# Cross-attention and mixture of experts on one core: the spreading of the softmax reciprocals, the place of the projection and of the sums, and the first rows

## What was changed

The reciprocals of the first three batches are stored to HBM and read back by DMA onto all partitions of their heads; VectorE multiplies them in place, all four groups in the third unit of the batch that follows. In these batches `spread` is gone. The sums of a batch's last two units stand behind the second scores, ahead of the values; the output projection stands behind the second scores too. The weighed values have five places for groups where there were eight pairs. The last unit's two rounds are no longer added by GpSimd: TensorE sums both halves. In the feed-forward part the last batch's sums, reciprocals, spreading and projection, and the second routing, come a block or more earlier. At the start the first context is loaded in two halves from two queues, its rows are turned as they are normalised, twice, so that ScalarE and VectorE read a copy each, and ScalarE writes the rounded part at once.

```diff
 SPREAD_AT = (4, 5)
-PROJECT_AT = 6
-ROUTE_AT = (10, 11, 16)
+PROJECT_AT = 5
+ROUTE_AT = (9, 10, 16)
...
-        o_sb = sb("o_sb", [P, PAIRS, NQ])
+        o_sb = sb("o_sb", [P, 2 * O_GROUPS, NQ])
+        recips = nc.dram_tensor("recips", [B - 1, HEADS, NQ], F32, kind="Internal").ap()
         o_scaled = sb("o_scaled", [P, PAIRS, NQ])
...
+        def o_rows(n):
+
+            at = 2 * (n % O_GROUPS)
+            return flat(o_sb[:, at:at + 2, :])
...
-            sp.dma_start(c_rows[:, 0:KT, :], ctx_in[0].rearrange("(t p) d -> p t d", p=P)).then_inc(in_ctx0, 16)
+            def spread_reciprocals(b):
+
+                heads = recips[b].rearrange("(g j) q -> j g q", j=GH)
+                sp.wait_ge(recip_done, b + 1)
+                for j in range(GH):
+                    sp.dma_start(heads[j], recip[32 * j:32 * j + G, :]).then_inc(recip_stored, 16)
+                sp.wait_ge(recip_stored, (b + 1) * GH * 16)
+                after(sp, y_done, b)
+                pairs = recips[b].rearrange("(p o) q -> o p q", o=2)
+                for odd in range(2):
+                    sp.dma_start(o_scaled[DH * odd:DH * odd + DH, :, :],
+                                 pairs[odd].partition_broadcast(DH)).then_inc(recip_spread, 16)
+
+            sp.dma_start(c_rows[:, 0:KT // 2, :], ctx_in[0, 0:NK // 2].rearrange("(t p) d -> p t d", p=P)).then_inc(in_ctx0, 16)
...
             sp.dma_start(w_ffn_raw[:], w1_t).then_inc(in_up, 16)
+            spread_reciprocals(0)
             sp.wait_ge(w12_lo_done, 2)
             sp.dma_start(w_ffn_raw[:], w2_t).then_inc(in_down, 16)
+            spread_reciprocals(1)
 
             sp.wait_ge(split_done, 2 * B)
             sp.wait_ge(c_hi_done, B)
             sp.dma_start(exp_raw, consts[:, C_EXP:C_EXP + E * P]).then_inc(in_exp, 16)
+            spread_reciprocals(2)
...
-                pe.wait_ge(split_done, 2)
+                pe.wait_ge(split_done, 1)
...
-                pe.wait_ge(ksum_done, n + 1)
-                for j in range(GH):
-                    ins = mm(bank(SUM_B)[32 * j:32 * j + 32, 0:NQ], sel_sum[:, g, :], key_sum[:, n % 3, j, :],
-                             start=(g == 0), stop=(g == G - 1))
+                if n < UNITS - 1:
+                    pe.wait_ge(ksum_done, n + 1)
+                    parts = [key_sum[:, n % 3, :, :]]
+                else:
+
+                    pe.wait_ge(half_done, 2 * UNITS)
+                    parts = [half_sum[:, r, :, :] for r in range(2)]
+                for i, part in enumerate(parts):
+                    for j in range(GH):
+                        ins = mm(bank(SUM_B)[32 * j:32 * j + 32, 0:NQ], sel_sum[:, g, :], part[:, j, :],
+                                 start=(g == 0), stop=(g == G - 1 and i == len(parts) - 1))
                 ins.then_inc(sums_done, 1)
 
-            def spread(b, k, banks=SPREAD_B):
+            def spread(k):
 
                 if k == 0:
                     pe.wait_ge(sel_done, 1)
-                    pe.wait_ge(recip_done, b + 1)
-                again = [j for j in range(k) if banks[j] == banks[k]]
+                    pe.wait_ge(recip_done, B)
+                again = [j for j in range(k) if SPREAD_LAST_B[j] == SPREAD_LAST_B[k]]
                 if again:
-                    pe.wait_ge(scaled_done, b * 4 + again[-1] + 1)
+                    pe.wait_ge(scaled_done, (B - 1) * 4 + again[-1] + 1)
                 for pair in (2 * k, 2 * k + 1):
-                    dst = bank(banks[k])[:, (pair % 2) * NQ:(pair % 2) * NQ + NQ]
+                    dst = bank(SPREAD_LAST_B[k])[:, (pair % 2) * NQ:(pair % 2) * NQ + NQ]
                     ins = mm(dst, sel_head[:, pair, :], recip_parts[:], start=True, stop=True)
                 ins.then_inc(spread_done, 1)
...
                 if n:
                     weigh(n - 1)
-                if s == 1 and b:
-                    spread(b - 1, 0)
+                scores(n, 1)
                 if s == 3 and b:
                     project(b - 1)
-                scores(n, 1)
+                if s == 0 and b:
+                    sums(n - 2)
+                    sums(n - 1)
...
                     route(0, 2)
-                if s in (1, 2) and b:
-                    spread(b - 1, s)
                 if n == 0:
                     pe.wait_ge(q_done, 2)
                     queries(2)
                 if n + 1 < UNITS:
                     values(n + 1, 0)
                     values(n + 1, 1)
-                if s == 0 and b:
-                    sums(n - 2)
-                    sums(n - 1)
...
-                if s == 2 and b:
-                    spread(b - 1, 3)
                 if s == 3:
                     sums(n - 3)
                     sums(n - 2)
...
+            for t in range(KT):
+                pe.wait_ge(norm0_done, t + 1)
+
+                turn(bank(0)[:, t * P:], [c_rows[:, t, :]])
+                ins = turn(bank(2)[:, t * P:], [c_rows[:, t, :]])
+            ins.then_inc(turned0, 1)
+            pe.wait_ge(norm0_done, KT + QT)
+            turn(bank(1), [x_rows[:, t, :] for t in range(QT)])
+            turn(bank(3), [x_rows[:, t, :] for t in range(QT)]).then_inc(turned0, 1)
...
             up(0)
             up(1)
             weigh(UNITS - 1)
+            sums(UNITS - 2)
+            sums(UNITS - 1)
...
+                if n == SPREAD_AT[0]:
+                    for i in (0, 1, 2):
+                        spread(i)
                 if n >= LAG:
                     down(n - LAG)
-                if n == 2:
-                    sums(UNITS - 2)
-                    sums(UNITS - 1)
                 if n == FT + 1:
                     spread_weights(E)
-                if n in SPREAD_AT:
-                    for k in (0, 1, 2) if n == SPREAD_AT[0] else (3,):
-                        spread(B - 1, k, SPREAD_LAST_B)
+                if n == SPREAD_AT[1]:
+                    spread(3)
...
                 act.wait_ge(pv_done, 2 * n + 2)
-                after(act, scaled_done, (b - 1) * 4 + g + 1)
+                after(act, scaled_done, n - O_GROUPS + 1)
                 if n == 0:
                     act.wait_ge(sel_done, 1)
-                copy(flat(o_sb[:, 2 * g:2 * g + 2, :]), bank(PV_B)).then_inc(pv_taken, 1)
+                copy(o_rows(n), bank(PV_B)).then_inc(pv_taken, 1)
...
+                late = n == UNITS - 2 or s == 3 and b
+                if late:
                     exps(n, 1, 1)
                 if n + 1 < UNITS:
                     values_out(n + 1, 0)
                     values_out(n + 1, 1)
-                if n != UNITS - 2:
+                if not late:
                     exps(n, 1, 1)
...
+            nc.scalar.dma_start(c_rows[:, KT // 2:KT, :], ctx_in[0, NK // 2:].rearrange("(t p) d -> p t d", p=P)
+                                ).then_inc(in_ctx0_more, 16)
...
-            affine_rows(cT_all[:, 0, :], bank(0), 2).then_inc(affine0, 1)
-            act.wait_ge(affine0, 1)
-            context_hi(0)
+            affine_rows(c_parts[:, 0, 0, :], bank(0), 2).then_inc(c_hi_done, 1)
+            act.wait_ge(turned0, 2)
+            affine_rows(x_parts[:, 0, 0, :], bank(1)[:, 0:NQ], 0).then_inc(x_hi_done, 1)
...
+            def first_rows():
+
+                dve.wait_ge(in_first, 32)
+                dve.wait_ge(turned0, 1)
+                chain.put(v.tensor_scalar(cT_all[:, 0, :], bank(2), vec_sb[:, 2:3], vec_sb[:, 3:4], ALU.mult, ALU.add))
+                dve.wait_ge(turned0, 2)
+                chain.put(v.tensor_scalar(xT_all[:, 0, :], bank(3)[:, 0:NQ], vec_sb[:, 0:1], vec_sb[:, 1:2], ALU.mult,
+                                          ALU.add))
+                chain.wait()
+                dve.wait_ge(c_hi_done, 1)
+                v.tensor_tensor(c_parts[:, 0, 1, :], cT_all[:, 0, :], c_parts[:, 0, 0, :].bitcast(F32),
+                                ALU.subtract).then_inc(split_done, 1)
                 dve.wait_ge(x_hi_done, 1)
                 v.tensor_tensor(x_parts[:, 0, 1, :], xT_all[:, 0, :], x_parts[:, 0, 0, :].bitcast(F32),
-                                ALU.subtract).then_inc(split_done, 1)
-
-            def first_context_lo():
-                dve.wait_ge(c_hi_done, 1)
-                v.tensor_tensor(c_parts[:, 0, 1, :], cT_all[:, 0, :], c_parts[:, 0, 0, :].bitcast(F32),
                                 ALU.subtract).then_inc(split_done, 1)
...
             def reciprocals(b):
                 dve.wait_ge(sums_done, b * G + G)
                 sums_in = bank(SUM_B)[:, 0:NQ]
+                if b < B - 1:
+                    after(dve, recip_stored, b * GH * 16)
+                    v.reciprocal(recip[:], sums_in).then_inc(recip_done, 1)
+                    return
                 chain.link(v.reciprocal(sums_in, sums_in))
-                after(dve, spread_done, b * 4)
                 chain.link(v.tensor_copy(recip_hi[:], sums_in))
                 v.scalar_tensor_tensor(recip_parts[:], recip_hi[:].bitcast(F32), minus, sums_in, ALU.mult,
```

(85 more changed lines are left out.)

## The program it belongs to

```python
x = x + xattn(layernorm(x), ctx)
x = x + ffn(layernorm(x))

def xattn(latents, context):
    lat, ctx = layer_norm(latents, g_lat, b_lat), layer_norm(context, g_ctx, b_ctx)
    q = heads(lat @ Wq)
    k, v = heads(ctx @ Wkv)
    k = apply_rope(k, cos, sin)
    attn = softmax(clip(q @ k.T * DHEAD ** -0.5, -11, 11))
    return merge(attn @ v) @ Wo + bo

def ffn(x):
    top_logits, top_idx = top_k(x @ router_w.T, 2)
    combine = scatter(softmax(top_logits), top_idx)
    hmid = gelu(einsum('th,efh->etf', x, w1) + b1)
    y = einsum('etf,ehf->eth', hmid, w2) + b2
    return einsum('eth,te->th', y, combine)
```

## Baseline

| | |
|---|---|
| median of 3 runs | 288.61 us (288.52 to 290.0) |
| the profiled execution's own time | 288.38 us |
| its span, first to last instruction | 286.6 us |
| mean granted TensorE clock | 0.997 |
| TensorE (PE) busy | 274.0 us, 96% |
| VectorE (DVE) busy | 204.8 us, 71% |
| GpSimd (POOL) busy | 199.4 us, 70% |
| ScalarE (ACT) busy | 163.9 us, 57% |

### One profiled run, no edit

How to read it: one execution, slowest core, us unless ns; L and a number is a source line. 1 busy time by engine, 2 the same in 40 slices (tenths; PEclk the granted TensorE clock), 3 DMA queues, 4 the chain that set the end, 5 groups by cost and what they waited for, 6 DMA issues and landing times.

```text
span 286.6 us, 6326 instructions
## 1 busy us (share of the span) xinstructions
PE 274.0 (96%) x2517; PEld 210.5 (73%) x2517; DVE 204.8 (71%) x362; ACT 163.9 (57%) x246; POOL 199.4 (70%) x153
## 2 busy tenths in 40 slices
PE   6798899999999999999999999999999999969994
PEld 6686677677777878676777877776886598858882
DVE  5899774968679493956996664899767577865543
ACT  1756976546566843554565156545526472867872
POOL 2357989879759574896596847729675874867882
PEclk9999999999999999999999999999999999999998
DMA  6990000000000000420000000000000000000101
GB/s 201 340 303 0 2 2 1 2 0 2 2 1 2 0 2 0 150 75 0 3 2 0 2 0 2 2 0 2 0 3 0 2 1 0 3 0 1 39 0 37
DMA packets 7613, 8.52 MB, mean 30 GB/s; under 512 B 912, under 2 KB 6432, under 8 KB 7328
## 3 DMA queue, kind: packets, MB, share of 16 engines
q1 hardware_dynamic: 7584, 8.12, 9.0%
HBM read 7.59 MB, written 0.52 MB: 28 GB/s over the span
## 4 chain that ended last, share of the span: by engine, by line
PE 49%; POOL 25%; issue 13%; DVE 5%; ACT 4%; DMA 1%; POOLq 1%; DVEq 0%; ACTq 0%
PE ps L474 14%; PE ps L493 13%; POOL w_split L1359 11%; POOL half_sum L1280 8%; PE ps L393 6%; PE ps L395 5%; PE ps L394 5%; POOL key_sum L1288 5%; PE ps L528 3%; PE ps L507 2%; POOL rstd L1270 2%; PE ps L399 1%; PE ps L521 1%; ACT e_buf L776 1%; DMA cT_all<-ctx_in 1%
## 5 line engine op out<-in xcount | busy, mean ns | idle before, releaser
L1280 POOL TENSOR_TENSOR half_sum<-e_buf 128x512 f32<-128x512 f32 x64 | 89.1, 1414 | 51.3 <-DVE e_buf L1002 51.1
L776 ACT ACTIVATE e_buf<-ps 128x1024 f32<-128x1024 f32 x64 | 63.8, 1027 | 64.2 <-PE ps L474 64.2
L1002 DVE TENSOR_SCALAR e_buf<-e_buf 128x1024 f32<-128x1024 f32 x64 | 60.7, 972 | 30.0 <-ACT e_buf L776 30.0
L474 PE MATMUL ps<-q_sb,k_rot 32*128 32x256 f32 x1024 | 64.5, 387 | 0.8 <-DVE k_rot L1201 0.8
L493 PE MATMUL ps<-e_buf,v_sb 128*64 128x256 f32 x512 | 58.8, 382 | 0.1
L474 PEld LDWEIGHTS ps<-q_sb,k_rot 32*128 32x128 f32 x1024 | 49.3, 184 | 12.7 <-issue 7.6
L493 PEld LDWEIGHTS ps<-e_buf,v_sb 128*64 128x64 f32 x512 | 35.8, 137 | 21.3 <-issue 5.5
L1359 POOL TENSOR_TENSOR w_split<-e_buf,w_split 128x512 fp32r<-128x512 f32 x31 | 39.7, 1293 | 11.5 <-ACT w_split L903 11.2
L1288 POOL TENSOR_TENSOR key_sum<-half_sum 128x512 f32<-128x512 f32 x32 | 44.5, 1411 | 1.3
L1214 DVE TENSOR_TENSOR e_buf<-e_buf,ps 128x512 f32<-128x512 f32 x32 | 21.5, 685 | 18.0 <-ACT e_buf L897 11.6
L897 ACT ACTIVATE e_buf<-ps,b_sb 128x512 f32<-128x512 f32 x32 | 21.9, 688 | 8.2 <-PE ps L395 8.2
(11 more groups left out here) (136 smaller groups left out, 475.8 us busy)
## 6 DMA issues: line engine op xcount, KB each, us to landing
w_ffn_raw<-w_t SPq DMA_DIRECT2D x2, 1024.0 KB, 5.2
cT_all<-ctx_in SPq DMA_DIRECT2D x1, 768.0 KB, 8.5
e_buf<-wk SPq DMA_DIRECT2D x1, 512.0 KB, 4.4
e_buf<-wq SPq DMA_DIRECT2D x1, 512.0 KB, 5.2
e_buf<-wv SPq DMA_DIRECT2D x1, 512.0 KB, 6.6
o_sb<-consts SPq DMA_DIRECT2D x1, 512.0 KB
wo_sb<-wo SPq DMA_DIRECT2D x1, 512.0 KB
cT_all<-consts SPq DMA_DIRECT2D x1, 512.0 KB, 3.5
```

The lines of the kernel that those rows point to most:

```text
L474: ins = mm(bank(h)[:, (kt % 2) * NQ:(kt % 2 + 1) * NQ], k_rot[rows, n % 2, half, kt * P:(kt + 1) * P], q_sb[rows, n % 2, half, :], start=( ...
L776: nc.scalar.activation(e_at(n, r)[:, 2 * i:2 * i + 2, :, :].rearrange("p h k q -> p (h k q)"), flat(ps[i][:, :, :]), ACT.Exp, scale=SCALE) ...
L1002: v.tensor_scalar(e, e, E_MIN, E_MAX, ALU.max, ALU.min).then_inc(clip_done, 1)
L1280: ins = nc.gpsimd.tensor_tensor(half_sum[:, r, heads, :], e[:, heads, 0, :], e[:, heads, 1, :], ALU.add)
```

## Expected

The prediction took TensorE to bound the kernel where most of the change acts, so matmul time removed comes off the end. Gains less 0.5 us of costs summed to 6.4 us, giving 282.2 us, range 279.8 to 285.5.

## Timing with the edit

New time over old: 1.0151, so slower.

The changed kernel takes 293.6 us (median of 4 runs, 293.36 to 294.15) beside 289.31 us (288.52 to 290.08) for the kernel before: ratio 1.0151, 95% interval 1.0112 to 1.0191. Executions of one kernel differ with the mean granted clock: of 23 of the kernel before, eleven at 0.997 or 1.000 took 288.22 to 288.56 us and twelve at 0.991 to 0.994 took 289.88 to 290.1 us.

A forecast was written before the change was run, and what follows sets the result against it.

The forecast's parts named there:

- the sum: Whole kernel: gains of 3.4, 0.6, 2.0, 0.5 and 0.4 us less 0.5 us, together 6.4 us.
- Spreads and switches: Attention, three batches: spreading matmuls leave TensorE, 1.15 us per batch, 3.4 us; moved sums save one switch each, 0.6 us.
- The first rows: Kernel start: one ScalarE pass less, first keys wait less, one VectorE pass more; TensorE's 0.4 us wait goes.
- The start of the feed-forward part: Last sums no longer wait for 2.54 us of GpSimd additions; TensorE can use perhaps 0.5 us.
- tighter waits and four matmuls more: Last projection, a block earlier, may wait for scaling; sums of two halves add four matmuls: 0.5 us cost.
- The second routing: Feed-forward part: TensorE waits 2.4 us for routing weights; their arithmetic comes over one block earlier, gaining 2 us.
- The rival named, a late broadcast: Reciprocals' broadcast takes three times a 5.2 us load, VectorE stalls three times some 3 us: about 291 us; slower 0.05.

## Afterwards

### Why the prediction was wrong

The forecast was 282.2 us, 2% faster, and the kernel became 1.5% slower (293.6 us).

**The main cause: one VectorE instruction in the last unit of the attention.** The change moves the third batch's residual, 0.41 us, behind the last clip (the residual is VectorE's addition of the projected result to `x`). The sums of the last batch write the bank that this residual reads, and in the last unit the experts' parts and two clips stand ahead of it, some 4 us of VectorE's work, of which about 2.1 us is two instructions held up beside GpSimd's additions. TensorE sat idle for 4.2 us before the sums and then ran in part at the lower clock, 0.68 and 0.75 granted in the two windows of 3 us that follow. From the weighing in that unit to the last weighing a lead of 3.4 us over the kernel before became a lag of 2.1 us. With that residual alone put ahead of the experts' parts the kernel took 288.05 us, 5.5 us less by the ratios. With only the late projection and residual of the last unit put into the kernel before, that kernel became 1.1% slower, with a wait of 3.4 us at the same place.

**The step that failed:** the sum had no term for the residual; this move was put at nothing, without a reason. The premise of the sum, that TensorE bounds the kernel so that matmul time taken out comes off the end, held until the last unit, where TensorE waited for VectorE. In the two batches before, the same order costs nothing: between projection and sums TensorE has the projections of values, queries and keys of coming units, 3.9 us of them in each, and VectorE reaches the residual within 0.6 us of the projection's end. The last unit has none of these projections, so nothing covers the wait. The prediction names no operation of the last unit but GpSimd's additions.

**Spreads and switches: right.** 1.35 us was forecast for a batch (1.15 us for the spreads, 0.2 us for the switch); the opening scores of the third batch came 1.58 us earlier where those of the second came 0.34 us earlier, 1.24 us for a batch. In all 3.4 us had been gained when the last unit began its weighing.

**The first rows: right.** Of 0.4 us forecast, 0.34 us stood at the opening of the second batch.

**The start of the feed-forward part: wrong, the second cause.** A gain of 0.5 us, for sums that no longer wait for GpSimd's additions, less 0.5 us for tighter waits and four matmuls more was forecast. By the trace 3.7 us go there: the lag behind the kernel before grows from 2.1 to 5.8 us. The sums, now ahead of the spreading of the experts' weights, delay the first block's weighting, for which TensorE waits 0.48 us through ScalarE; the reciprocals, 1.76 us and two short operations, stand before the second block's weighting, for which it waits 1.04 us; and the granted clock is 0.50 in the window that follows (232 to 234 us). With the order of the whole feed-forward part put back, the changed kernel took 291.33 us, 0.7% of the time before less, and in its trace the lag stays at about 2 us from the last weighing to the end; on top of the early residual the same edit brought 0.4% more by the ratios (0.9959 to 0.9921, whose intervals just overlap; the executions at a mean clock of 1.000 do not, with 287.35 to 287.46 us and 285.51 to 286.35 us). What each of the moves in it costs alone was not measured.

**The second routing: mis-sized.** 2.0 us of the 2.4 us wait were to go; by the trace 0.7 us do (the lag falls from 5.8 to 5.1 us). The weights do come in time, but the small operations that make them now run on VectorE in one piece, from 254.0 to 257.1 us (two of them, on 4 columns, take 0.77 and 1.11 us beside GpSimd's remainder, L1401, where the first routing's took 0.17 and 0.16 us), with the next block's weighting (L1256) behind them, and the wait returns through ScalarE as 1.6 us. The timeline of the changed kernel shows the passage: the routing's small operations on VectorE, the weighting after them, ScalarE's idle time, and TensorE's.

```profile
255.01 1.11 DVE L1124 TENSOR_TENSOR top<-top 128x4 f32<-128x4 f32 x1
...
257.10 0.69 DVE L1256 TENSOR_TENSOR e_buf<-e_buf,ps 128x512 f32<-128x512 f32 x1
...
257.83 0.62 ACT L937 CAST w_split<-e_buf 128x512 fp32r<-128x512 f32 x1 [2.51 <-DVE e_buf L1256]
...
259.18 0.47 PE L417 MATMUL ps<-w_split,w_ffn 128*128 128x512 f32 x1 [1.63 <-ACT e_buf L931]
```

**The rival named, a late broadcast, did not come about.** Its halves landed in 4.9 to 7.2 us; in the second batch they were issued at 76.36 us and needed at 89.66 us. Two of its figures were off all the same: from the issue of the stores (74.11 us) to the scaling there are 15.6 us and not two units of 12 us, and three times 3 us with the route's 2.0 us lost come to 293.2 us and not to about 291 us. That the kernel took 293.6 us is chance beside that sum.

With the residual early and the feed-forward order put back, the kernel took 287.54 us, ratio 0.9921: what is left of the change is a gain of 0.8%, 2.3 us of the 3.4 us that the attention saves. In that kernel's trace 0.9 us of these go into a wait of the last weighing for its clips. Its profiled execution lost another 1.6 us or so with the clock behind the unchanged routing wait; the three executions at a mean clock of 1.000 (285.51 to 286.35 us) show no such fall.

### What to carry to other kernels

When an operation moves later in one engine's list, look for who waits for its output buffer as well as for its result, and look in every round of the loop: the first and the last rounds lack the work that hides a wait in the others. A matmul taken out of a stage that TensorE bounds is worth its time in the chain (here 1.24 us for a batch, forecast as 1.35 us), but a move has no certain price until the lists of all engines around the new place have been read. Behind a wait of a few microseconds count the clock too, and do not take the length of an instruction of VectorE from a stretch where GpSimd is idle.

### What the runs showed of the hardware

The clock behind a wait. After the idle 4.2 us the granted clock was 0.68 and 0.75 in the next two windows of 3 us, and in the chain of the changed kernel a matmul on 512 columns there takes 0.43 us and, when the clock is back, 0.24 us:

```profile
220.16 0.43 PE ps L418
...
221.76 0.24 PE ps L419
```

These are the engine's two levels, 1.2 and 2.4 GHz. A shorter wait may or may not be followed by the fall: with the routing's 2.4 us wait in both, the profiled kernel before kept 1.00 from 252 to 258 us (its wait ended at 254.83 us), while the one with both edits fell to 0.50 behind a wait that ended at 252.44 us. In the Trainium skill, "TensorE: Matmul & The Clock Gate", Part 1 (The HAM clock gate) lists these two states, with the lower one as the default, and says that activity releases the throttle; the trace agrees on the two levels, with 0.43 us against 0.24 us for matmuls of one size.

Two operands in SBUF (here every tile but `ps`, which is in PSUM) on VectorE. The scaling that reads both operands from SBUF (L1058) took up to 2.6 times as long as the one that reads one from PSUM (L1065; min/median/max in ns, first and last start):

```profile
L1058 DVE TENSOR_TENSOR o_scaled<-o_scaled,o_sb x12: 677/1352/1774, 89.7 to 202.8; 128x512 f32<-128x512 f32 x12
L1065 DVE TENSOR_TENSOR o_scaled<-ps,o_sb x4: 678/683/691, 233.4 to 237.1; 128x512 f32<-128x512 f32 x4
```

The median of 1352 ns is the middle between two groups, and none of the twelve took so long. The three that began ahead of GpSimd's addition or beside none (at 94.47, 147.21 and 202.75 us) took 677 or 678 ns. The nine that began while one was running ended 0.54 to 0.55 us after it ended, whether they had begun 0.2 to 0.4 us before its end (739 to 950 ns) or 1.2 us before it (1754 to 1774 ns). In the Trainium skill, "SBUF — State Buffer", section Who interferes with whom, a VectorE instruction with two SBUF inputs contends with a GpSimd instruction that reads SBUF, and the one that comes second waits for the other to end. The trace agrees for VectorE in all twelve cases; no run here changes GpSimd's work to isolate it.

With 14.9 us for the twelve, that is some 6.7 us of VectorE more than at 683 ns each; no wait of TensorE in this trace is put down to them. In the last unit and at the second routing, two instructions each ended 0.02 to 0.55 us after the GpSimd instruction beside which they began, and these stand in lists that TensorE waits for.
